# The comparison by edge reads its row of numbers from PSUM, and the scans read the seam flags from their table

## The chip, the cores and the metric

The kernel runs on one core of one Trainium2 chip. Its time is the device time of one execution in microseconds. Engines are written as the profile writes them: PE (TensorE), DVE (VectorE), ACT (ScalarE), POOL (GpSimd) and SP (SyncE). POOL cannot address PSUM, the accumulator memory beside TensorE; DVE and ACT read and write both PSUM and SBUF.

## The reference

A graph network over 6250 nodes of 128 features, 100000 edges, 8 heads of 16 features, 8 node types and 8 edge types, two layers deep. The edges come sorted by their destination. One layer, cut to what matters:

```
k, q, v = typed_linear(x, ntype, Wk / Wq / Wv)          # (6250, 8, 16)
kw = rel_apply(k[src], etype, Watt)
a  = (kw * q[dst]).sum(-1) * pri[:, etype].T / SQRT_D   # score by edge and head
ex = exp(a - segment_max(a, dst)[dst])
alpha = ex / (segment_sum(ex, dst)[dst] + 1e-16)
agg = segment_sum(alpha[..., None] * rel_apply(v[src], etype, Wmsg), dst)
out = silu(typed_linear(agg, ntype, Wa))                # then gate with x, layer norm
```

After two layers the result goes through one more linear and is added to x.

## The kernel before, in words

Three node stages and two edge stages run in turn. A node stage writes to HBM the queries (`node_q`) and, for each node and each edge type, a row of key and message features (`node_kv`, 256 floats). The change lies in the edge stage, `edge_stage`, which runs once per layer.

The 100000 edges make 782 tiles of 128 edges, in 56 batches of G = 14 tiles (the last has 12). Each engine has its program, and each runs a loop over steps, in which three batches are in flight: `new` (products of key and query), `mid` (softmax within the batch) and `old` (sums by destination). The order of work on an engine is the order in its `step`; semaphores tie the engines together.

- POOL only gathers. For each tile one indirect DMA (L1249) fetches the 128 rows of `node_kv` of the tile's edges into `rows`; there are three row buffers (U = 3), and a buffer is free when the sums of the batch three before are done. The wait for a batch's rows comes in two parts, the first 8 tiles and the rest.
- SP loads the window of queries of each tile (`qw`, L1230) and the edges' ranks within their window as a row (`rank_row`, L1223).
- DVE makes two one-hot matrices for each batch, 128 x 1792 elements each. `one_hot` (L1263, the comparison by row) compares `rank_row` with `number_ps`, one number per partition, which was copied into PSUM at the start of the stage. `one_hot_by_edge` (L1270, the comparison by edge) compares the ranks by edge (`tab["rank"]`, bf16, each repeated 128 times) with `c["row"]`, the numbers 0 to 127 as a row (float32), repeated for each tile. `products` (L1281) multiplies the gathered keys with the spread queries in PSUM, `scores` (L1286) sums over a head's features, `messages` (L1366) multiplies the messages with alpha in PSUM.
- The softmax of a batch is in `own_maxima` and `own_shares`. The scores stand transposed, one partition for each tile and head, 112 in all, 128 edges along it. Scans along the edges make maxima and sums by run of equal destination: L1297 and L1299 over the flags `seam` (0 within a run, -BIG at its ends), L1308 over `same` (1 or 0) and the exponentials, L1310 over `seam` again. The flags of all batches lie in a table, `tab["seam"]` (112 x 56 x 129, bf16). ACT's `flags(b)` copies one batch's part of it into `seam` (L1437) and makes `same` from it (L1438); both wait until `alpha` of the batch before is made, and `own_maxima` waits for both.
- ACT also makes the exponentials (L1445, L1452), copies the scales of a batch out of PSUM (L1457, semaphore `scale_sb`) and adds the sums into `acc` (`means`, L1426 and L1430).
- PE spreads the queries to the edges (L1489, into `ps_q`), transposes scores and alpha (L1500, L1513), and sums the messages by destination (L1478). `ps_a` and `ps_b` are one PSUM bank each of small things: `ps_b` holds `alpha_ps` (L1513) and `scale_ps` (L1522).

DVE's step, which sets where everything stands: products(new, 0); one_hot_by_edge(mid), own_maxima(mid); gains(old, 0); products(new, 1); one_hot(next); own_shares(mid); gains(old, 1); joined_tops, messages, joined_sums of mid; products(new, 2) and (new, 3); gains(old, 2); scores(new); gains(old, 3).

Of the kernel before, what the change touches and what calls it, by code (L numbers as in the profile page):

```python
# [19 lines left out]
BF16 = mybir.dt.bfloat16  # L20
I32 = mybir.dt.int32
ALU = mybir.AluOpType
ACT = mybir.ActivationFunctionType
AX = mybir.AxisListType

P = 128
# [3 lines left out]
H = 8  # L30
# [8 lines left out]
G = 14  # L39
GH = G * H  # L40
# [8 lines left out]
BIG = 1e30  # L49
# [1099 lines left out]
SIZES = (G,) * (B - 1) + (EDGE_TILES - (B - 1) * G,)  # L1149
BATCHES = len(SIZES)  # L1150
FIRST = tuple(sum(SIZES[:b]) for b in range(BATCHES + 1))
# [5 lines left out]
def edge_stage(nc, c, s, rows_in, spent, l, tab, scratch, acc, weights):  # L1157
# [10 lines left out]
    with ExitStack() as st:  # L1168
        sb = lambda n, sh, d=F32: st.enter_context(nc.sbuf_tensor(f"g{l}_{n}", sh, d))
# [5 lines left out]
        hot = [sb(f"hot{u}", [P, G, P]) for u in range(2)]  # L1175
        score = sb("score", [P, G, H])
        top, shifted, exp_t, total, alpha = (sb(n, [GH, P]) for n in ("top", "shifted", "exp_t", "total", "alpha"))
# [2 lines left out]
        before, joint, coeff, add = (sb(n, [H, G]) for n in ("before", "joint", "coeff", "add"))  # L1180
        below, grown, part, share = (sb(n, [H, 2, G]) for n in ("below", "grown", "part", "share"))
        whole = sb("whole", [H, G])
        seam = sb("seam", [GH, P + 1], BF16)
        same = sb("same", [GH, P + 1], BF16)
        scale = [sb(f"scale{u}", [P, 2, G]) for u in range(2)]
        gained = [sb(f"gained{u}", [P, FOUR]) for u in range(BANKS)]
# [3 lines left out]
        ps_a, ps_b = pb("ps_a", [P, 512]), pb("ps_b", [P, 512])  # L1190
        score_t, ends_ps = ps_a[0:GH, 0:P], ps_a[0:H, P:P + 4 * G]
        fwd, upto, number_ps = ps_a[0:GH, 2 * P:3 * P], ps_a[0:GH, 3 * P:4 * P], ps_a[:, 2 * P - 1:2 * P]
        inverse = fwd
        alpha_ps, scale_ps = ps_b[:, 0:GH], ps_b[:, P:P + 2 * G]
        first_top, last_top, first_sum, last_sum = (ends_ps[:, n * G:(n + 1) * G] for n in range(4))

        def over(body, more):
# [11 lines left out]
        def windows(engine, regs, b, g):  # L1209
            if g == 0:  # L1210
                at, n = FIRST[b] // G * NB, SIZES[b]
                engine.reg_load(regs[0:n], tab["w0"][0:1, at:at + n])
            return engine.snap(regs[g], min_val=0, max_val=N)

        with nc.Block(no_gpsimd_drain=True) as block:
# [39 lines left out]
            def _(dve):  # L1255
                v = nc.vector
# [8 lines left out]

                def one_hot_by_edge(b):
                    at, n = FIRST[b], SIZES[b]
                    if b >= 2:
                        dve.wait_ge(s["sums"], GROUP[b - 1])
                    v.tensor_tensor(hot[b % 2][:, 0:n, :], tab["rank"][:, at:at + n].rearrange("p (g o) -> p g o", o=1).to_broadcast([P, n, P]),  # L1270
                                    c["row"][:, :].rearrange("p (o r) -> p o r", o=1).to_broadcast([P, n, P]), ALU.is_equal).then_inc(s["hot"], 1)

                def products(b, k):
                    four = FOURS[b][k]
# [14 lines left out]
                def of_tiles(a, rows_):  # L1289
                    return c["tile_mask"][0:rows_, :].rearrange("p (o g) -> p o g", o=1).to_broadcast([rows_, 2, G]), \  # L1290
                        a[0:rows_, 0:P:P - 1].rearrange("p (a o) -> p a o", o=1).to_broadcast([rows_, 2, G])

                def own_maxima(b):
                    m = SIZES[b] * H
                    dve.wait_ge(s["score_t"], b + 1)
                    dve.wait_ge(s["flags"], 2 * b + 2)
                    v.tensor_tensor_scan(fwd[0:m, :], seam[0:m, 0:P], score_t[0:m, :], -BIG, ALU.add, ALU.max).then_inc(s["chain"], 1)  # L1297
                    dve.wait_ge(s["chain"], b * CHAIN + 1)
                    v.tensor_tensor_scan(top[0:m, ::-1], seam[0:m, 1:P + 1][:, ::-1], fwd[0:m, ::-1], -BIG, ALU.add, ALU.max).then_inc(s["chain"], 1)  # L1299
                    dve.wait_ge(s["chain"], b * CHAIN + 2)  # L1300
                    v.tensor_tensor(shifted[0:m, :], score_t[0:m, :], top[0:m, :], ALU.subtract).then_inc(s["shifted"], 1)  # L1301
                    mask, two = of_tiles(top, m)
                    v.tensor_tensor(ends[0:m, 0:2, :], mask, two, ALU.mult).then_inc(s["ends"], 1)

                def own_shares(b):
                    m = SIZES[b] * H
                    dve.wait_ge(s["exp_t"], b + 1)
                    v.tensor_tensor_scan(upto[0:m, :], same[0:m, 0:P], exp_t[0:m, :], 0.0, ALU.mult, ALU.add).then_inc(s["chain"], 1)  # L1308
                    dve.wait_ge(s["chain"], b * CHAIN + 3)
                    v.tensor_tensor_scan(total[0:m, ::-1], seam[0:m, 1:P + 1][:, ::-1], upto[0:m, ::-1], -BIG, ALU.add, ALU.max).then_inc(s["chain"], 1)  # L1310
                    dve.wait_ge(s["chain"], b * CHAIN + 4)
                    mask, two = of_tiles(total, m)
                    v.tensor_tensor(ends[0:m, 2:4, :], mask, two, ALU.mult).then_inc(s["ends"], 1)
                    v.reciprocal(inverse[0:m, :], total[0:m, :]).then_inc(s["chain"], 1)
                    dve.wait_ge(s["chain"], b * CHAIN + 5)
                    v.tensor_tensor(alpha[0:m, :], exp_t[0:m, :], inverse[0:m, :], ALU.mult).then_inc(s["alpha"], 1)  # L1316
# [86 lines left out]
                v.memset(tops[:, 0:1], -BIG).then_inc(s["zeroed"], 1)  # L1403
                v.memset(sums_of[:, 0:1], 0.0).then_inc(s["zeroed"], 1)
                v.tensor_copy(number_ps, c["number"][:, :]).then_inc(s["zeroed"], 1)
                dve.wait_ge(s["zeroed"], 4)
                one_hot(0)
                over(step, 2)

            @block.scalar  # L1410
            def _(act):
                a = nc.scalar
                regs = [act.alloc_register(f"act_window{l}_{k}") for k in range(G)]

                def means(b, k):

                    q = GROUP[b] + k
                    for n, g in enumerate(FOURS[b][k]):
                        w, tile = windows(act, regs, b, g), FIRST[b] + g
                        if n == 0:  # L1420
                            act.wait_ge(s["gained"], q + 1)
                        if tile == 0:
                            act.wait_ge(s["zeroed"], 4)
                        else:
                            act.wait_ge(s["copied"], tile)
                        a.activation(acc[:, bass.ds(w + 1, P - 1)], ps_sum[q % BANKS][:, n, 1:P], ACT.Copy).then_inc(s["copied"], 1)  # L1426
                        if tile > 0:
                            act.wait_ge(s["joined"], tile)
                        at = acc[:, bass.ds(w, 1)]
                        a.activation(at, at, ACT.Identity, scale=scale[b % 2][:, 0, g:g + 1], bias=gained[q % BANKS][:, n:n + 1]).then_inc(s["joined"], 1)  # L1430

                def flags(b):
                    m, first = SIZES[b] * H, FIRST[b] % G * H
                    if b >= 1:
                        act.wait_ge(s["alpha"], b)
                    of_batch = tab["seam"][first:first + m, FIRST[b] // G, :]
                    a.activation(seam[0:m, :], of_batch, ACT.Copy).then_inc(s["flags"], 1)  # L1437
                    a.activation(same[0:m, :], of_batch, ACT.Relu, bias=c["ones"][first:first + m, 0:1]).then_inc(s["flags"], 1)  # L1438

                def step(b):  # L1440
                    new, mid, old = in_flight(b)
                    has = lambda batch, k: batch is not None and k < len(FOURS[batch])
                    if mid is not None:
                        act.wait_ge(s["shifted"], mid + 1)
                        a.activation(exp_t[0:SIZES[mid] * H, :], shifted[0:SIZES[mid] * H, :], ACT.Exp).then_inc(s["exp_t"], 1)  # L1445
                    if has(old, 0):
                        means(old, 0)
                    if has(old, 1):
                        means(old, 1)
                    if mid is not None:  # L1450
                        act.wait_ge(s["below"], 2 * mid + 2)
                        a.activation(grown[:, :, 0:SIZES[mid]], below[:, :, 0:SIZES[mid]], ACT.Exp).then_inc(s["grown"], 1)  # L1452
                    if has(old, 2):
                        means(old, 2)
                    if mid is not None:
                        act.wait_ge(s["scale_ps"], mid + 1)
                        a.activation(scale[mid % 2][:, :, 0:SIZES[mid]], scale_ps[:, 0:2 * SIZES[mid]].rearrange("p (a g) -> p a g", a=2), ACT.Copy).then_inc(s["scale_sb"], 1)  # L1457
                    if has(old, 3):
                        means(old, 3)
                    if new is not None:  # L1460
                        flags(new)

                over(step, 2)
                act.wait_ge(s["joined"], EDGE_TILES)
# [130 lines left out]
```

## Time and profile before

| | us |
|---|---|
| median of 3 runs | 2901.67 |
| the three runs | 2899.59, 2951.75, 2901.67 |
| the profiled execution | 2899.21 |
| its span, first to last instruction | 2897.5 |
| POOL busy in the span | 2053.9 |
| DVE busy in the span | 2349.0 |

The profile is of one execution. The first edge stage lies between some 349 and 1400 us of the span, the second between some 1655 and 2715 us; the node stages lie before, between and after. Numbers of lines, as L1249, are those of the kernel before.

### The profile page before, as it was taken

The page shows a single profiled execution, that of the slowest core. Times are in us where ns is not written, and L with a number is a line of the kernel's source. Part 1 is how long each engine was busy: PE and PEld are TensorE (multiplying, and loading weights), DVE is VectorE, ACT ScalarE, POOL GpSimd, SP SyncE. Part 2 cuts the span into 40 slices and gives each one's busy share as a digit, 9 for nine tenths or more (in the row PEclk, how much of TensorE's full clock was granted, in tenths as well). Part 3 has the DMA queues.
Part 4 walks back from the last instruction along what each step waited for, and adds up shares of the span by engine and source line. Part 5 has one row for each costly group of instructions (what it writes and reads, how often), then busy time and mean ns, then how long its engine had stood idle before and what let it go on. Part 6 is the DMA issues. An engine that isn't in the chain of part 4 may idle for free. (4 is left out here: it accounts for less than half of the span.)

```text
span 2897.5 us, 49121 instructions
## 1 busy us (share of the span) xinstructions
PE 1773.6 (61%) x11035; PEld 1562.7 (54%) x11035; DVE 2349.0 (81%) x5620; ACT 1305.7 (45%) x4704; POOL 2053.9 (71%) x2030
## 2 busy tenths in 40 slices
PE   1967556666566666656677546566566655556566
PEld 1855445565555555555555445555555555555444
DVE  6977678888888888888678678888888888888587
ACT  0037524444444444444577624444444444444555
POOL 2736677777777777777377677777777777777276
PEclk8579867767777777777689867777777777776655
DMA  5548876555556656555277766565556655555311
GB/s 131 85 169 352 310 208 176 174 174 175 173 175 176 177 175 176 174 175 160 71 277 273 282 197 175 172 177 174 173 174 176 177 175 175 172 174 164 127 46 38
DMA packets 386054, 512.90 MB, mean 177 GB/s; under 512 B 74934, under 2 KB 297836, under 8 KB 373269
## 3 DMA queue, kind: packets, MB, share of 16 engines
q0 software_dynamic: 101952, 328.62, 35.7%
q1 hardware_dynamic: 274712, 179.39, 21.3%
q10 hardware_dynamic: 9104, 1.86, 0.3%
q8 instruction: 85, 1.39, 0.2%
q14 instruction: 201, 1.64, 0.2%
HBM read 382.63 MB, written 142.96 MB: 181 GB/s over the span
## 5 line engine op out<-in xcount | busy, mean ns | idle before, releaser
L1249 POOL DMA_INDIRECT g_rows<-node_kv,edge_key_sb x1564 | 1589.9, 1017 | 482.7 <-issue 469.5
L1426 ACT ACTIVATE acc<-g_ps_sum 128x127 f32 x1564 | 413.2, 264 | 682.3 <-DVE g_gained L1359 550.7
L1489 PE MATMUL g_ps_q<-g_qw,g_hot_t 128*128 128x128 f32 x3128 | 626.2, 362 | 53.7 <-DMA g_qw<-node_q 53.7
L1489 PEld LDWEIGHTS g_ps_q<-g_qw,g_hot_t 128*128 128x128 f32 x3128 | 584.0, 275 | 59.9 <-DMA g_qw<-node_q 54.9
L1430 ACT ACTIVATE acc<-acc,g_gained,g_scale x1564 | 599.9, 384 | 1.0 <-issue 0.2
L1478 PE MATMUL g_ps_sum<-g_hot,g_rows 128*128 128x128 f32 x3128 | 592.8, 359 | 0.0
L1478 PEld LDWEIGHTS g_ps_sum<-g_hot,g_rows 128*128 128x128 f32 x3128 | 571.3, 276 | 0.1
L1281 DVE TENSOR_TENSOR g_rows<-g_rows,g_ps_q 128x512 f32<-128x512 f32 (+1 forms) x446 | 264.4, 610 | 242.4 <-DMA g_rows<-node_kv,edge_key_sb 217.4
L1512 PE MATMUL g_ps_a<-g_ends,head_of_row 112*8 112x56 f32 x224 | 37.0, 263 | 608.5 <-DVE g_alpha L1316 608.5
L1512 PEld LDWEIGHTS g_ps_a<-g_ends,head_of_row 112*8 112x8 f32 x224 | 13.6, 88 | 626.8 <-issue 626.8
L1445 ACT ACTIVATE g_exp_t<-g_shifted 112x128 f32<-112x128 f32 x112 | 34.6, 309 | 508.8 <-DVE g_shifted L1301 505.2
L1286 DVE TENSOR_REDUCE g_score<-g_rows 128x112 f32<-128x1792 f32 x112 | 225.7, 2015 | 0.1
L1270 DVE TENSOR_TENSOR g_hot<-edge_rank_sb,row_iota 128x1792 f32<-128x1792 bf16 x112 | 225.6, 2014 | 0.0
L1263 DVE TENSOR_TENSOR g_hot_t<-g_rank_row,g_ps_a 128x1792 f32<-128x1792 bf16 x112 | 225.3, 2011 | 0.1
L1366 DVE TENSOR_TENSOR g_rows<-g_rows,g_ps_b 128x1792 f32<-128x1792 f32 x112 | 223.6, 1997 | 0.0
L1105 POOL DMA_INDIRECT n_ag<-node_agg,node_sum_row x112 | 109.2, 975 | 123.7 <-DMA node_agg<-n_agg 86.5
L1069 PE MATMUL n_wide<-bd,n_kv_t 32*128 32x256 f32 x1792 | 137.5, 422 | 78.6 <-DVE n_kv L882 49.5
L882 DVE COPY n_kv<-n_wide 128x512 f32<-128x512 f32 x224 | 143.8, 684 | 38.7 <-PE n_wide L1069 33.3
L979 ACT ACTIVATE n_kv<-n_wide 128x512 f32<-128x512 f32 x224 | 121.7, 596 | 88.2 <-PE n_wide L1069 74.5
L1109 POOL DMA_INDIRECT node_q<-n_q_sb,node_slot x112 | 110.6, 987 | 71.0 <-ACT n_q_sb L992 37.5
L1114 POOL DMA_INDIRECT node_kv<-n_kv,node_id x112 | 112.6, 1005 | 61.4 <-issue 31.1
L1069 PEld LDWEIGHTS n_wide<-bd,n_kv_t 32*128 32x128 f32 x1792 | 90.9, 196 | 104.3 <-ACT n_kv_t L986 90.9
(249 smaller groups left out, 2926.5 us busy)
## 6 DMA issues: line engine op xcount, KB each, us to landing
g_qw<-node_q SPq DMA_DIRECT2D x1564, 64.0 KB
g_rank_row<-edge_rank SPq DMA_DIRECT2D x110, 448.0 KB
g_rows<-node_kv,edge_key_sb POOLq DMA_INDIRECT x1564
node_agg<-n_agg SPq DMA_DIRECT2D x24, 256.0 KB, 2.1
node_rows<-node_x SPq DMA_DIRECT2D x2, 1792.0 KB
node_q<-l_blank_q SPq DMA_DIRECT2D x1, 3200.0 KB
node_q<-n_q_sb,node_slot POOLq DMA_INDIRECT x112
node_kv<-n_kv,node_id POOLq DMA_INDIRECT x112
```

The source lines that it names most:

```text
L882: v.tensor_copy(kv[i % KV][:, :, :, q * 32:(q + 1) * 32].rearrange("p r a f -> p a r f"), wide[:, q, :].rearrange("p (a r f) -> p a r f", ...
L1069: ins = t.matmul(wide[:, q, k * HALF_R:(k + 1) * HALF_R], kv_t[i % 2][at, k, :], bd[k][at, :, :].rearrange("p r f -> p (r f)"), start=True ...
L1249: g_.indirect_dma_start(out=rows[b % U][:, g, :], out_offset=None, in_=scratch["kv"][:, :], in_offset=bass.IndirectOffsetOnAxis(ap=tab["ke ...
L1263: v.tensor_tensor(hot_t[b % 2][:, 0:n, :].rearrange("p g e -> p (g e)"), rank_row[:, 0:n * P], number_ps.to_broadcast([P, n * P]), ALU.is_ ...
L1270: v.tensor_tensor(hot[b % 2][:, 0:n, :], tab["rank"][:, at:at + n].rearrange("p (g o) -> p g o", o=1).to_broadcast([P, n, P]), c["row"][:, ...
L1281: v.tensor_tensor(half, half, ps_q[(GROUP[b] + k) % BANKS][:, 0:len(four), :], ALU.mult).then_inc(s["prod"], 1)
L1286: v.reduce_sum(score[:, 0:n, :], rows[b % U][:, 0:n, 0:D].rearrange("p g (h d) -> p g h d", h=H), axis=AX.X).then_inc(s["score"], 1)
L1366: v.tensor_tensor(half, half, alpha_ps[:, 0:n * H].rearrange("p (g h o) -> p g h o", h=H, o=1).to_broadcast([P, n, H, HS]), ALU.mult).then ...
L1426: a.activation(acc[:, bass.ds(w + 1, P - 1)], ps_sum[q % BANKS][:, n, 1:P], ACT.Copy).then_inc(s["copied"], 1)
L1430: a.activation(at, at, ACT.Identity, scale=scale[b % 2][:, 0, g:g + 1], bias=gained[q % BANKS][:, n:n + 1]).then_inc(s["joined"], 1)
L1478: ins = t.matmul(ps_sum[q % BANKS][:, n, :], rows[b % U][:, g, D:2 * D], hot[b % 2][:, g, :], start=True, stop=True)
L1489: ins = t.matmul(ps_q[q % BANKS][:, n, :], hot_t[b % 2][:, g, :], qw[b % 2][:, g, :], start=True, stop=True)
```

## The change

The row of numbers `c["row"]` is copied once at the start of each edge stage into a free part of the PSUM bank `ps_b`, and `one_hot_by_edge` reads it there. From the second batch on, `one_hot_by_edge` waits for `scale_sb` of the batch before, since that bank is also written by PE and read by ACT. The scans L1297, L1299 and L1310 read the seam flags in `tab["seam"]`; the tile `seam` and ACT's copy into it (L1437) are gone, and the wait for ACT's flags, now one for each batch, stands ahead of the scan over `same` (L1308) in place of the first scan.

```diff
--- before.py
+++ after.py
@@ -1180,7 +1180,6 @@
         before, joint, coeff, add = (sb(n, [H, G]) for n in ("before", "joint", "coeff", "add"))
         below, grown, part, share = (sb(n, [H, 2, G]) for n in ("below", "grown", "part", "share"))
         whole = sb("whole", [H, G])
-        seam = sb("seam", [GH, P + 1], BF16)
         same = sb("same", [GH, P + 1], BF16)
         scale = [sb(f"scale{u}", [P, 2, G]) for u in range(2)]
         gained = [sb(f"gained{u}", [P, FOUR]) for u in range(BANKS)]
@@ -1191,7 +1190,7 @@
         score_t, ends_ps = ps_a[0:GH, 0:P], ps_a[0:H, P:P + 4 * G]
         fwd, upto, number_ps = ps_a[0:GH, 2 * P:3 * P], ps_a[0:GH, 3 * P:4 * P], ps_a[:, 2 * P - 1:2 * P]
         inverse = fwd
-        alpha_ps, scale_ps = ps_b[:, 0:GH], ps_b[:, P:P + 2 * G]
+        alpha_ps, scale_ps, row_ps = ps_b[:, 0:GH], ps_b[:, P:P + 2 * G], ps_b[:, 2 * P:3 * P]
         first_top, last_top, first_sum, last_sum = (ends_ps[:, n * G:(n + 1) * G] for n in range(4))
 
         def over(body, more):
@@ -1265,10 +1264,12 @@
 
                 def one_hot_by_edge(b):
                     at, n = FIRST[b], SIZES[b]
+                    if b >= 1:
+                        dve.wait_ge(s["scale_sb"], b)
                     if b >= 2:
                         dve.wait_ge(s["sums"], GROUP[b - 1])
                     v.tensor_tensor(hot[b % 2][:, 0:n, :], tab["rank"][:, at:at + n].rearrange("p (g o) -> p g o", o=1).to_broadcast([P, n, P]),
-                                    c["row"][:, :].rearrange("p (o r) -> p o r", o=1).to_broadcast([P, n, P]), ALU.is_equal).then_inc(s["hot"], 1)
+                                    row_ps.rearrange("p (o r) -> p o r", o=1).to_broadcast([P, n, P]), ALU.is_equal).then_inc(s["hot"], 1)
 
                 def products(b, k):
                     four = FOURS[b][k]
@@ -1293,10 +1294,9 @@
                 def own_maxima(b):
                     m = SIZES[b] * H
                     dve.wait_ge(s["score_t"], b + 1)
-                    dve.wait_ge(s["flags"], 2 * b + 2)
-                    v.tensor_tensor_scan(fwd[0:m, :], seam[0:m, 0:P], score_t[0:m, :], -BIG, ALU.add, ALU.max).then_inc(s["chain"], 1)
+                    v.tensor_tensor_scan(fwd[0:m, :], tab["seam"][0:m, b, 0:P], score_t[0:m, :], -BIG, ALU.add, ALU.max).then_inc(s["chain"], 1)
                     dve.wait_ge(s["chain"], b * CHAIN + 1)
-                    v.tensor_tensor_scan(top[0:m, ::-1], seam[0:m, 1:P + 1][:, ::-1], fwd[0:m, ::-1], -BIG, ALU.add, ALU.max).then_inc(s["chain"], 1)
+                    v.tensor_tensor_scan(top[0:m, ::-1], tab["seam"][0:m, b, 1:P + 1][:, ::-1], fwd[0:m, ::-1], -BIG, ALU.add, ALU.max).then_inc(s["chain"], 1)
                     dve.wait_ge(s["chain"], b * CHAIN + 2)
                     v.tensor_tensor(shifted[0:m, :], score_t[0:m, :], top[0:m, :], ALU.subtract).then_inc(s["shifted"], 1)
                     mask, two = of_tiles(top, m)
@@ -1305,9 +1305,10 @@
                 def own_shares(b):
                     m = SIZES[b] * H
                     dve.wait_ge(s["exp_t"], b + 1)
+                    dve.wait_ge(s["flags"], b + 1)
                     v.tensor_tensor_scan(upto[0:m, :], same[0:m, 0:P], exp_t[0:m, :], 0.0, ALU.mult, ALU.add).then_inc(s["chain"], 1)
                     dve.wait_ge(s["chain"], b * CHAIN + 3)
-                    v.tensor_tensor_scan(total[0:m, ::-1], seam[0:m, 1:P + 1][:, ::-1], upto[0:m, ::-1], -BIG, ALU.add, ALU.max).then_inc(s["chain"], 1)
+                    v.tensor_tensor_scan(total[0:m, ::-1], tab["seam"][0:m, b, 1:P + 1][:, ::-1], upto[0:m, ::-1], -BIG, ALU.add, ALU.max).then_inc(s["chain"], 1)
                     dve.wait_ge(s["chain"], b * CHAIN + 4)
                     mask, two = of_tiles(total, m)
                     v.tensor_tensor(ends[0:m, 2:4, :], mask, two, ALU.mult).then_inc(s["ends"], 1)
@@ -1403,7 +1404,8 @@
                 v.memset(tops[:, 0:1], -BIG).then_inc(s["zeroed"], 1)
                 v.memset(sums_of[:, 0:1], 0.0).then_inc(s["zeroed"], 1)
                 v.tensor_copy(number_ps, c["number"][:, :]).then_inc(s["zeroed"], 1)
-                dve.wait_ge(s["zeroed"], 4)
+                v.tensor_copy(row_ps, c["row"][:, :]).then_inc(s["zeroed"], 1)
+                dve.wait_ge(s["zeroed"], 5)
                 one_hot(0)
                 over(step, 2)
 
@@ -1420,7 +1422,7 @@
                         if n == 0:
                             act.wait_ge(s["gained"], q + 1)
                         if tile == 0:
-                            act.wait_ge(s["zeroed"], 4)
+                            act.wait_ge(s["zeroed"], 5)
                         else:
                             act.wait_ge(s["copied"], tile)
                         a.activation(acc[:, bass.ds(w + 1, P - 1)], ps_sum[q % BANKS][:, n, 1:P], ACT.Copy).then_inc(s["copied"], 1)
@@ -1430,12 +1432,10 @@
                         a.activation(at, at, ACT.Identity, scale=scale[b % 2][:, 0, g:g + 1], bias=gained[q % BANKS][:, n:n + 1]).then_inc(s["joined"], 1)
 
                 def flags(b):
-                    m, first = SIZES[b] * H, FIRST[b] % G * H
+                    m = SIZES[b] * H
                     if b >= 1:
                         act.wait_ge(s["alpha"], b)
-                    of_batch = tab["seam"][first:first + m, FIRST[b] // G, :]
-                    a.activation(seam[0:m, :], of_batch, ACT.Copy).then_inc(s["flags"], 1)
-                    a.activation(same[0:m, :], of_batch, ACT.Relu, bias=c["ones"][first:first + m, 0:1]).then_inc(s["flags"], 1)
+                    a.activation(same[0:m, :], tab["seam"][0:m, b, :], ACT.Relu, bias=c["ones"][0:m, 0:1]).then_inc(s["flags"], 1)
 
                 def step(b):
                     new, mid, old = in_flight(b)
```

## Rows read from the trace of the kernel before

**Rows 1.** The page: busy time of the engines, and the group of the gathers.
```profile
PE 1773.6 (61%) x11035; PEld 1562.7 (54%) x11035; DVE 2349.0 (81%) x5620; ACT 1305.7 (45%) x4704; POOL 2053.9 (71%) x2030
...
L1249 POOL DMA_INDIRECT g_rows<-node_kv,edge_key_sb x1564 | 1589.9, 1017 | 482.7 <-issue 469.5
```

**Rows 2.** Waits: total us, times, longest. Then the durations of L1249.
```profile
POOL g_rows L1249 <- issue: 469.5, 1535, 2.1
DVE g_rows L1281 <- DMA g_rows<-node_kv,edge_key_sb: 217.4, 110, 6.3
...
L1249 POOL DMA_INDIRECT g_rows<-node_kv,edge_key_sb x1564: 942/946/2730, 349.2 to 2687.6; - x196
```

**Rows 3.** Timeline, 602 to 625 us: start, duration, instruction, idle time before it.
```profile
602.39 0.69 DVE L1281 TENSOR_TENSOR g_rows<-g_rows,g_ps_q 128x512 f32<-128x512 f32 x1 [2.28 <-DMA g_rows<-node_kv,edge_key_sb]
603.00 2.02 DVE L1270 TENSOR_TENSOR g_hot<-edge_rank_sb,row_iota 128x1792 f32<-128x1792 bf16 x1
...
603.57 2.25 POOL L1249 DMA_INDIRECT g_rows<-node_kv,edge_key_sb  x1 [0.30 <-issue]
...
606.81 2.02 DVE L1263 TENSOR_TENSOR g_hot_t<-g_rank_row,g_ps_a 128x1792 f32<-128x1792 bf16 x1
607.38 0.95 POOL L1249 DMA_INDIRECT g_rows<-node_kv,edge_key_sb  x1 [0.30 <-issue]
...
608.63 0.95 POOL L1249 DMA_INDIRECT g_rows<-node_kv,edge_key_sb  x1 [0.30 <-issue]
608.74 0.43 DVE L1308 TENSOR_TENSOR_SCAN g_ps_a<-g_same,g_exp_t 112x128 f32<-112x128 bf16 x1
...
612.39 2.00 DVE L1366 TENSOR_TENSOR g_rows<-g_rows,g_ps_b 128x1792 f32<-128x1792 f32 x1
...
613.63 0.95 POOL L1249 DMA_INDIRECT g_rows<-node_kv,edge_key_sb  x1 [0.30 <-issue]
...
619.06 0.17 ACT L1457 ACTIVATE g_scale<-g_ps_b 128x28 f32<-128x28 f32 x1
...
619.89 0.95 POOL L1249 DMA_INDIRECT g_rows<-node_kv,edge_key_sb  x1 [0.30 <-issue]
...
620.89 0.69 DVE L1281 TENSOR_TENSOR g_rows<-g_rows,g_ps_q 128x512 f32<-128x512 f32 x1 [1.88 <-DMA g_rows<-node_kv,edge_key_sb]
...
621.49 2.02 DVE L1270 TENSOR_TENSOR g_hot<-edge_rank_sb,row_iota 128x1792 f32<-128x1792 bf16 x1
```

**Rows 4.** Timeline: the first and the last of the 110 stretched gathers.
```profile
382.75 2.02 DVE L1270 TENSOR_TENSOR g_hot<-edge_rank_sb,row_iota 128x1792 f32<-128x1792 bf16 x1
383.57 2.03 POOL L1249 DMA_INDIRECT g_rows<-node_kv,edge_key_sb  x1 [0.30 <-issue]
...
2684.41 2.02 DVE L1270 TENSOR_TENSOR g_hot<-edge_rank_sb,row_iota 128x1792 f32<-128x1792 bf16 x1
2684.80 2.45 POOL L1249 DMA_INDIRECT g_rows<-node_kv,edge_key_sb  x1 [0.30 <-issue]
```

**Rows 5.** VectorE's groups by shape, 360 to 2710 us.
```profile
L1281 DVE TENSOR_TENSOR g_rows<-g_rows,g_ps_q 128x512 f32<-128x512 f32 x336 | 228.0, 678 | 242.4 <-DMA g_rows<-node_kv,edge_key_sb 217.4 <-PE g_ps_q L1489 24.7 <-issue 0.3
...
L1297 DVE TENSOR_TENSOR_SCAN g_ps_a<-g_seam,g_ps_a 112x128 f32<-112x128 bf16 x110 | 46.5, 422 | 0.0
```

**Rows 6.** Line L1437's durations; ScalarE's wait ahead of its exponential, 600 to 1200 us.
```profile
L1437 ACT ACTIVATE g_seam<-seam_flags x112: 297/298/314, 348.5 to 2699.3; 112x129 bf16<-112x129 bf16 x110, 96x129 bf16<-96x129 bf16 x2
...
ACT g_exp_t L1445 <- DVE g_shifted L1301: 132.9, 33, 5.4
```

**Rows 7.** Timeline of VectorE at the start of the first edge stage.
```profile
355.23 0.15 DVE L1405 COPY g_ps_a<-number 128x1 f32<-128x1 f32 x1
...
372.37 0.69 DVE L1281 TENSOR_TENSOR g_rows<-g_rows,g_ps_q 128x512 f32<-128x512 f32 x1 [14.92 <-PE g_ps_q L1489]
```

**Rows 8.** Timeline: the one gather that began inside the scan L1308.
```profile
2672.07 0.43 DVE L1308 TENSOR_TENSOR_SCAN g_ps_a<-g_same,g_exp_t 112x128 f32<-112x128 bf16 x1
...
2672.23 1.02 POOL L1249 DMA_INDIRECT g_rows<-node_kv,edge_key_sb  x1 [0.31 <-issue]
```

## The prediction

> **What bounds the kernel now.** I begin with the table of engines and the group lines for the whole run [rows 1]. VectorE is the busiest engine by share, 81%, GpSimd is at 71%. A share doesn't say which of them sets the pace in a stage, so the next view is the list of waits [rows 2]. VectorE waited 217.4 us, 110 times, for the rows that GpSimd's gathers bring. Of GpSimd's own idle time before gathers, 482.7 us [rows 1], 469.5 are "issue", 0.306 us for each of 1535 gathers: the fixed gap between two of its instructions. It waits for nobody, and VectorE waits for it. So through both edge stages GpSimd's chain of gathers sets the end, and VectorE has about 217.4 / 110 = 1.98 us to spare in each batch of 14 edge tiles.
>
> A gather takes 0.946 us in the median and up to 2.73 us [rows 2]. Their sum is 1589.9 us; 1564 gathers of the median would be 1564 x 0.946 = 1479.5 us. So **110.4 us** of the run are gathers that took longer than the rest. The timeline of a batch [rows 3] shows which. The gathers follow one another at 1.25 us (607.38, 608.63) except for one per batch: 2.25 us from 603.57. It began while VectorE was in the comparison by edge of L1270 (603.00 to 605.02) and ended 0.80 us after it. The first and the last of 110 such pairs stand in [rows 4]: the comparison from 382.75 ends at 384.77, the gather at 385.60; the one from 2684.41 ends at 2686.43, the gather at 2687.25. Each time the gather ends some 0.8 us behind the comparison, wherever it had begun. There are 112 comparisons, and the last of each stage runs after the last gather.
>
> Is it this instruction, or any long one of VectorE's? The comparison by row, L1263, is as long (2.02 us both), its type and shape are the same, and its second operand is in PSUM. During it the gather from 607.38 takes 0.95 us [rows 3]. The messages, L1366, take 2.00 us and also have one input in SBUF and one in PSUM; the gather that starts in them, at 613.63, takes 0.95 us. The 110 stretched gathers are used up by L1270. What sets L1270 apart is that both of its inputs lie in SBUF.
>
> A rule of the Trainium skill bears on this, and it points both ways (SBUF — State Buffer, section "Who interferes with whom"). It states that a VectorE instruction with two SBUF inputs contends with a GpSimd instruction that reads SBUF, which is what [rows 3] and [rows 4] look like. The same section lists tensor_tensor among the operations that did not stall a DMA of GpSimd's, and infers that generating descriptors needs the write interface, which tensor_tensor leaves free; by that the change would give nothing. The gathers of 2.25, 2.03 and 2.45 us beside L1270 speak against the inference, and I keep it as a rival below.
>
> **The change part by part.**
>
> (1) The comparison by edge reads its row of numbers out of PSUM. It then has one SBUF input, like L1263, and by the argument above no gather waits for it: 110.4 us go. All of it lies on GpSimd's chain, so all of it comes off the end, as long as nothing else takes over the pace. A batch's gathers then take 14 x 1.25 = 17.5 us in place of 18.5 (620.89 - 602.39 between two batches, [rows 3]). VectorE's own chain is 18.5 - 1.98 = 16.5 us a batch, so it still waits, about 1.0 us per batch.
>
> (2) What the comparison costs with a PSUM operand isn't in the trace. The nearest rows: L1263 reads one PSUM value repeated, 2.02 us for 1792 elements [rows 3]; L1281 reads 512 PSUM elements side by side in 0.678 us [rows 5], which for 1792 gives at most 3.5 x 0.678 = 2.37 us. I take 2.02, unchanged, by L1263. Even 2.37 lies inside the 1.0 us that VectorE still has, so this costs nothing; without that cover it would be 0.35 x 112 = 39 us at the worst.
>
> (3) The new wait ahead of the comparison: it needs ScalarE's copy of the scales of the batch before (L1457). Behind it on VectorE stand the comparison, both maximum scans and everything else of that batch; behind those, ScalarE's exponential and TensorE's alpha transpose. In [rows 3] that copy is over at 619.23, the comparison began at 621.49, of which 1.88 us were the wait for rows. If that wait shrinks by 1.0, the comparison comes at 620.5, still 1.3 us after the copy. With no wait for rows at all it would be 619.6, still after it. It costs nothing; a wait that outlasts this cover would cost a batch only what it takes beyond the 1.0 us that VectorE has to spare.
>
> (4) The scans read the flags from the table: same partitions, same type, same length, so 0.42 us each as now [rows 5]. ScalarE's copy, 0.298 us x 112 = 33 us, goes [rows 6]. ScalarE now waits 132.9 / 33 = 4.0 us per batch for VectorE ahead of its exponential [rows 6], so this only lengthens that wait. The wait for the flags moves from the first scan to the third; ScalarE makes them in the step before, one instruction earlier than now, so a wait that comes later holds nothing that is queued behind it (own_shares and what follows).
>
> (5) One copy of the row into PSUM at the start of a stage, 128 elements. The one-element copy L1405 takes 0.15 us [rows 7]; 127 more elements at L1281's 0.678 us for 512 add 0.17, so about 0.3 us. It stands ahead of the first comparison by row, and VectorE's next instruction after that waits 14.9 us for TensorE [rows 7]. Hidden, twice; without the cover 0.6 us.
>
> (6) What gets given back. With the stall gone, the gathers fall at other moments of VectorE's work, and there is one more instruction of some length with both inputs in SBUF: the scan L1308, 0.43 us, over "same" and the exponentials. Once in [rows 8] a gather starts inside it (2672.23, scan 2672.07 to 2672.50) and takes 1.02 us in place of 0.946: 0.075 us. The scan comes 6.35 us after the batch's first product (608.74 - 602.39), that is five gathers on, 5 x 1.25 = 6.25. So one begins inside it when the first product comes some 0.8 to 1.15 us after a gather's start; 620.89 - 619.89 = 1.00 in the second batch of [rows 3], and the place varies with the landing of the rows. Bounds: 0 if it never falls there, and if always, and at its start, 0.30 us x 110 = 33 us. I take the measured 0.075 x 110 = 8 us. The other instructions of a batch with two SBUF inputs (L1303, L1313 and some of joined_tops and joined_sums) have 14 or 28 elements per partition in place of 128 or 1792, and bring less.
>
> **Sum.** The profiled execution took 2899.2 us, its span 2897.5. 2899.2 - 110.4 + 8 = **2796.8**. The profiled run is 2.5 us below the median of the three (2901.67), and the fastest of the three is 2.1 us below it, so the two stand for the same time; I say **2797**.
>
> **The rivals.**
>
> A: The stretch is not of the two SBUF inputs, or the new form takes the same thing, so it stays. For it: L1270 always comes at the same place, just after the first products, so that its place could be the cause, or its first operand, which stays in SBUF with each number repeated 128 times. Against: L1263 and L1366. The time stays at 2899, at most a few us off. The skill's inference on tensor_tensor (same page and section) would end here too.
>
> B: The short scans take over more of the stall than in (6), each time near its 0.30 us: 2899.2 - 110.4 + 33 = 2822. For it: the gathers shift against VectorE by a whole stall. Against: the one measured case is 0.075.
>
> C, slower than before: PSUM is read at the pace of the scans. L1297 takes 0.42 us for 128 elements per partition [rows 5]; 1792 at that pace are 5.9 us. It would sit on VectorE in the middle of the batch: 16.5 - 2.0 + 5.9 = 20.4 us against 18.5, so 1.9 x 110 = +209 us, 3108. The comparison slows the kernel from 4.0 us on, where VectorE's chain passes 18.5. Against: a scan's pace is that of its recurrence, and L1366 and L1281 read PSUM at 1.1 and 1.3 us per 1000 elements [rows 3, 5].
>
> D: Something else becomes the bound between 16.5 and 18.5 us a batch, such as the landing of rows under a 6% denser traffic or the wait of (3), and half the gain stays: 2899.2 - 55 = 2844. Against: apart from "issue" GpSimd is idle for 482.7 - 469.5 = 13.2 us in all 1564 gathers [rows 1, 2], so nothing else is near it now.
>
> **How the numbers follow.** Forecast as summed, with (6) between 0 and about 15 us: 0.80. A 0.07, B 0.07, C 0.02, D 0.04. The range runs from 2784, the sum with nothing given back and a few us of run-to-run difference, to 2824, B's end; it leaves A, C and D out, 0.13, and some for sizes off. Faster by over 2% means below 2843, and 2% is about what a measurement of this kernel can tell from no change: forecast and B, and half of D, 0.89. Within 2%: A and the rest of D, 0.09. Slower: 0.02.
>
> **What would show it.** The longest gathers come down from 2.73 to under 1.3 us, their sum from 1589.9 to about 1488; VectorE's wait for rows from 217.4 to some 115 us; the comparison by edge stays at 2.02 us with its start behind L1457 by over 1 us; the line of ScalarE's copy is gone and its wait for VectorE grows by as much. The forecast is wrong if gathers still last about 2 us beside the comparison (A), if the gathers that grow now lie beside L1308 (B), if the comparison is longer than 3 us (C), or if VectorE's wait for rows is gone and GpSimd waits for TensorE in its place (D).

## The result and the profile after

The changed kernel took 2797.76 us (median of 10 runs, 2793.79 to 2850.75). The kernel before, over ten runs of which the three in its table are the first, has a median of 2950.6 us (2894.49 to 2954.94). Some executions of either kernel are disturbed and take about 50 us longer, six of those ten before and three of the ten after, so the two medians can't be set against each other, and the ratio is made from the others: **0.9643, with a 95% interval of 0.9628 to 0.9658**. The profiled execution took 2795.05 us against 2899.21, its span 2793.3 against 2897.5: 104.2 us less. The forecast from the profile was 102.4 less.

The page of the changed kernel, with the groups of the gathers, the products and the comparison by edge (busy us, mean ns of one, idle time before it and what ended it); lines have moved a little, L1249 is now L1248, L1270 is L1271, L1281 is L1282, L1263 is L1262 and L1308 is L1309:

```profile
PE 1738.2 (62%) x11035; PEld 1530.0 (55%) x11035; DVE 2349.0 (84%) x5622; ACT 1284.9 (46%) x4592; POOL 1945.3 (70%) x2030
...
L1248 POOL DMA_INDIRECT g_rows<-node_kv,edge_key_sb x1564 | 1481.7, 947 | 482.7 <-issue 466.4
...
L1282 DVE TENSOR_TENSOR g_rows<-g_rows,g_ps_q 128x512 f32<-128x512 f32 (+1 forms) x446 | 264.2, 610 | 139.7 <-DMA g_rows<-node_kv,edge_key_sb 115.1
...
L1271 DVE TENSOR_TENSOR g_hot<-edge_rank_sb,g_ps_b 128x1792 f32<-128x1792 bf16 x112 | 225.1, 2010 | 1.1 <-ACT g_scale L1457 1.1
```

VectorE is as busy as before to a tenth of a microsecond, 2349.0 us. GpSimd is 108.6 us less busy, and 108.2 of these are the gathers: 1589.9 us in [rows 1], 1481.7 now, with the same 482.7 us of idle time between them. This is what to see here: the engine with the highest share has done nothing faster, and the kernel is 3.6% shorter.

The gathers' durations (shortest, median, longest), and the waits of the changed kernel (total us, times, longest):

```profile
L1248 POOL DMA_INDIRECT g_rows<-node_kv,edge_key_sb x1564: 942/946/1143, 348.7 to 2581.2; - x196
```

```profile
POOL g_rows L1248 <- issue: 466.4, 1525, 2.1
...
DVE g_rows L1282 <- DMA g_rows<-node_kv,edge_key_sb: 115.1, 96, 5.5
```

The median gather is what it was in [rows 2], 0.946 us; the longest fell from 2.73 to 1.14. VectorE's wait for rows fell from 217.4 to 115.1 us, by nearly as much as the gathers.

The timeline of one batch, the stretch that answers to [rows 3]:

```profile
607.08 0.17 ACT L1457 ACTIVATE g_scale<-g_ps_b 128x28 f32<-128x28 f32 x1
...
608.20 0.69 DVE L1282 TENSOR_TENSOR g_rows<-g_rows,g_ps_q 128x512 f32<-128x512 f32 x1 [1.17 <-DMA g_rows<-node_kv,edge_key_sb]
608.50 0.95 POOL L1248 DMA_INDIRECT g_rows<-node_kv,edge_key_sb  x1 [0.30 <-issue]
608.80 2.02 DVE L1271 TENSOR_TENSOR g_hot<-edge_rank_sb,g_ps_b 128x1792 f32<-128x1792 bf16 x1
609.75 0.95 POOL L1248 DMA_INDIRECT g_rows<-node_kv,edge_key_sb  x1 [0.30 <-issue]
...
611.00 0.95 POOL L1248 DMA_INDIRECT g_rows<-node_kv,edge_key_sb  x1 [0.30 <-issue]
```

The gather from 609.75 starts in the middle of the comparison (608.80 to 610.82) and takes 0.95 us, where the one in [rows 3] took 2.25; the next follows 1.25 us later. The comparison stands 1.55 us behind the end of ScalarE's copy of the scales (607.25), so the new wait is passed at once in this batch.

### The profile page after: what moved, and what is told of

Its sections match the earlier page's. It is cut to its first block and busy times, and to the rows that moved or that the text cites. A ratio compares the mean times of both kernels' runs of the same rounds, so it can differ in the third digit from the quotient of the medians.

```text
span 2793.3 us, 49119 instructions
## 1 busy us (share of the span) xinstructions
PE 1738.2 (62%) x11035; PEld 1530.0 (55%) x11035; DVE 2349.0 (84%) x5622; ACT 1284.9 (46%) x4592; POOL 1945.3 (70%) x2030
## 5 line engine op out<-in xcount | busy, mean ns | idle before, releaser
L1248 POOL DMA_INDIRECT g_rows<-node_kv,edge_key_sb x1564 | 1481.7, 947 | 482.7 <-issue 466.4
L1489 PE MATMUL g_ps_q<-g_qw,g_hot_t 128*128 128x128 f32 x3128 | 615.8, 357 | 51.7 <-DMA g_qw<-node_q 51.7
L1489 PEld LDWEIGHTS g_ps_q<-g_qw,g_hot_t 128*128 128x128 f32 x3128 | 573.5, 271 | 58.0 <-DMA g_qw<-node_q 52.9
L1478 PE MATMUL g_ps_sum<-g_hot,g_rows 128*128 128x128 f32 x3128 | 574.1, 351 | 0.8 <-ACT acc L1432 0.8
L1478 PEld LDWEIGHTS g_ps_sum<-g_hot,g_rows 128*128 128x128 f32 x3128 | 550.5, 267 | 1.1 <-ACT acc L1432 1.0
L1282 DVE TENSOR_TENSOR g_rows<-g_rows,g_ps_q 128x512 f32<-128x512 f32 (+1 forms) x446 | 264.2, 610 | 139.7 <-DMA g_rows<-node_kv,edge_key_sb 115.1
L1445 ACT ACTIVATE g_exp_t<-g_shifted 112x128 f32<-112x128 f32 x112 | 34.7, 309 | 426.6 <-DVE g_shifted L1301 426.6
L1271 DVE TENSOR_TENSOR g_hot<-edge_rank_sb,g_ps_b 128x1792 f32<-128x1792 bf16 x112 | 225.1, 2010 | 1.1 <-ACT g_scale L1457 1.1
L1262 DVE TENSOR_TENSOR g_hot_t<-g_rank_row,g_ps_a 128x1792 f32<-128x1792 bf16 x112 | 225.2, 2011 | 0.5 <-DMA g_rank_row<-edge_rank 0.4
L1109 POOL DMA_INDIRECT node_q<-n_q_sb,node_slot x112 | 110.4, 985 | 71.0 <-ACT n_q_sb L992 37.5
```

The source lines that it names most:

```text
L1248: g_.indirect_dma_start(out=rows[b % U][:, g, :], out_offset=None, in_=scratch["kv"][:, :], in_offset=bass.IndirectOffsetOnAxis(ap=tab["ke ...
L1262: v.tensor_tensor(hot_t[b % 2][:, 0:n, :].rearrange("p g e -> p (g e)"), rank_row[:, 0:n * P], number_ps.to_broadcast([P, n * P]), ALU.is_ ...
L1282: v.tensor_tensor(half, half, ps_q[(GROUP[b] + k) % BANKS][:, 0:len(four), :], ALU.mult).then_inc(s["prod"], 1)
L1478: ins = t.matmul(ps_sum[q % BANKS][:, n, :], rows[b % U][:, g, D:2 * D], hot[b % 2][:, g, :], start=True, stop=True)
L1489: ins = t.matmul(ps_q[q % BANKS][:, n, :], hot_t[b % 2][:, g, :], qw[b % 2][:, g, :], start=True, stop=True)
```

## The experiments

**1. The operand alone.** The kernel before, with only the comparison by edge changed:

```diff
-                                    c["row"][:, :].rearrange(...)
+                                    row_ps.rearrange(...)
```

> The kernel before with one part of the change alone: the comparison by edge reads its row from PSUM (with the copy at the start of the stage and the wait for ScalarE's scales); ScalarE's copy of the flags and the scans over the copied tile stay. Theory T (only an instruction of VectorE with both inputs in SBUF holds a gather back): the whole gain, ratio 0.964 to the kernel before, some 2795 us in an undisturbed run; the sum of the gathers near 1482 us. Theory S (the scans and ScalarE's missing copy bring part of it): less, by up to 112 x 0.3 = 33 us.

Measured: ratio 0.9643 (0.9621 to 0.9665), profiled at 2795.4 us. The group of its gathers:

```profile
L1249 POOL DMA_INDIRECT g_rows<-node_kv,edge_key_sb x1564 | 1481.5, 947 | 482.8 <-issue 466.2 <-PE g_ps_sum L1481 11.6 <-POOLq L750 5.0
```

The whole gain: the sum of the gathers is within 0.2 us of the changed kernel's 1481.7.

**2. The scans alone.** The changed kernel, with the comparison by edge back on SBUF and without its new wait:

```diff
-                    if b >= 1:
-                        dve.wait_ge(s["scale_sb"], b)
...
-                                    row_ps.rearrange(...)
+                                    c["row"][:, :].rearrange(...)
```

> The other part alone: the scans read the flags in their table and ScalarE's copy is gone, while the comparison by edge reads its row from SBUF, without the wait for the scales. Theory T: no gain, ratio 1.00, some 2897 us, 110 stretched gathers and a sum of the gathers near 1590 us. Theory S: a gain of up to 33 us, ratio 0.99.

Measured: ratio 0.9996 (0.9985 to 1.0007). The durations of its gathers:

```profile
L1248 POOL DMA_INDIRECT g_rows<-node_kv,edge_key_sb x1564: 942/946/2762, 348.3 to 2688.6; - x196
```

The stall is all there (sum 1590.7 us). ScalarE's 33 us of copying are worth nothing that can be measured; 22.6 us of them come back as its wait ahead of the exponential (527.8 us in this run, against 505.2 in the kernel before).

**3. The same stall at another place.** In the changed kernel the comparison by row takes its number from SBUF:

```diff
-rank_row[:, 0:n * P], number_ps.to_broadcast([P, n * P]),
+rank_row[:, 0:n * P], c["number"][:, 0:1].to_broadcast([P, n * P]),
```

> The changed kernel, in which the other long comparison, by row, takes its number per partition from SBUF in place of PSUM, so that it has two SBUF inputs, 4.4 us after the batch's first product. Theory T: the stall comes back at this place, about as long: some 1.0 to 1.1 us in each of about 110 batches, 2900 to 2915 us, and the stretched gathers end 0.8 us behind this comparison. Rival A (it was the place in the step, or the ranks by edge repeated 128 times): no stretched gathers, ratio 0.964.

Measured: ratio 1.0044 (1.0024 to 1.0064), profiled at 2910.2 us. The group of its gathers, and the timeline of one batch:

```profile
L1248 POOL DMA_INDIRECT g_rows<-node_kv,edge_key_sb x1564 | 1596.5, 1021 | 482.6 <-issue 470.3 <-PE g_ps_sum L1478 7.3 <-POOLq L750 5.0
```

```profile
604.87 2.01 DVE L1271 TENSOR_TENSOR g_hot<-edge_rank_sb,g_ps_b 128x1792 f32<-128x1792 bf16 x1
605.86 0.95 POOL L1248 DMA_INDIRECT g_rows<-node_kv,edge_key_sb  x1 [0.30 <-issue]
...
608.68 2.02 DVE L1262 TENSOR_TENSOR g_hot_t<-g_rank_row,number 128x1792 f32<-128x1792 bf16 x1
...
609.61 1.90 POOL L1248 DMA_INDIRECT g_rows<-node_kv,edge_key_sb  x1 [0.30 <-issue]
```

The stall has moved with the two SBUF inputs: the gather that starts inside the comparison by row now ends at 611.51, 0.81 us after it, and the one inside the comparison by edge takes 0.95. Neither the place in the step nor the ranks repeated 128 times is needed for it, and rival A falls.

One rival is left by these three experiments: that any long instruction of VectorE without an operand in PSUM holds a gather, with one input or two. The trace of the kernel before settles it. The sum over a head's features, L1286, reads one tile in SBUF and writes to SBUF:

```profile
616.92 2.02 DVE L1286 TENSOR_REDUCE g_score<-g_rows 128x112 f32<-128x1792 f32 x1
...
617.39 0.95 POOL L1249 DMA_INDIRECT g_rows<-node_kv,edge_key_sb  x1 [0.30 <-issue]
```

216 gathers of that trace start while such a sum runs, and none of them takes more than 0.96 us. It takes the second SBUF input.

**4. The comparison in four pieces.** In the changed kernel, the comparison by edge with both inputs in SBUF again, without the new wait, as four instructions in place of one:

```diff
+                    cuts = [0, 4, 8, 11, n]
+                    for lo, hi in zip(cuts, cuts[1:]):
+                        ins = v.tensor_tensor(hot[b % 2][:, lo:hi, :], ...)
```

> The comparison by edge with both inputs in SBUF as before, but in four instructions of 4, 4, 3 and 3 tiles (some 0.68 and 0.54 us each); flags and scans as changed. Theory T1 (a gather is held until the one instruction that runs ends): the stall falls to about 0.33 us a batch, worked out from where the gathers start; sum of gathers near 1479.5 + 37 = 1517, time some 2832 us. Theory T2 (instructions back to back hold it until the last has ended): the stall grows with the 0.4 us that the pieces add, to 1.3 us a batch, sum near 1625, some 2935 us. Theory T3 (a slowing in proportion to the overlap): about as long as in the kernel before, 2897 us.

Measured: ratio 0.9747 (0.9719 to 0.9776), median 2827.76 us. The group of its gathers and one batch of its timeline (the four pieces in one row):

```profile
L1248 POOL DMA_INDIRECT g_rows<-node_kv,edge_key_sb x1564 | 1514.9, 969 | 482.7 <-issue 464.9 <-PE g_ps_sum L1480 12.8 <-POOLq L750 5.0
```

```profile
613.27 2.23 DVE L1272 TENSOR_TENSOR g_hot<-edge_rank_sb,row_iota 128x512 f32<-128x512 bf16 x4
...
613.97 1.41 POOL L1248 DMA_INDIRECT g_rows<-node_kv,edge_key_sb  x1 [0.30 <-issue]
```

The sum is 1514.9 - 1479.5 = 35.4 us above that of the median gather, where 37 were expected of T1. The second piece, by itself, is this row:

```profile
613.87 0.69 DVE L1272 TENSOR_TENSOR g_hot<-edge_rank_sb,row_iota 128x512 f32<-128x512 bf16 x1
```

The gather from 613.97 started inside it and ends at 615.38, 0.82 us after its end (614.56) and before the last piece is over (615.50). So a gather waits for the end of the instruction that runs, not for the end of VectorE's stretch of such work. VectorE works 249 us on the pieces against 226 on the whole comparisons, and the kernel is still 2.5% faster than before: a cure where no PSUM is left, worth seven tenths of this one.

**5 and 6. How much VectorE has to spare.** The changed kernel with one and with three more comparisons of four tiles per batch, into tiles that nobody reads:

```diff
+                        v.tensor_tensor(spare[u][:, :, :], tab["rank"][:, at:at + FOUR]..., row_ps..., ALU.is_equal)
```

> The changed kernel with one more comparison of four tiles by VectorE in each batch, into a tile that nobody reads (one SBUF input, the other in PSUM, 128 x 512, about 0.62 us at its place behind the comparison by edge). Theory T (GpSimd's gathers set the pace, VectorE waits 115.1 / 110 = 1.05 us a batch for rows): hidden but for the ends of the two stages, 2796 to 2799 us, VectorE's wait for rows falls to some 50 us. Rival (VectorE is already at the bound in part of the batches): in proportion, up to 112 x 0.62 = 69 us more, 2863 us.

> The changed kernel with three more such comparisons in each batch, into three tiles that nobody reads, about 1.85 us. Theory T: the 1.05 us that VectorE waited are used up, and the rest shows in full: 0.8 us x 110 = 88 us and some 3 us at the ends, about 2886 us; VectorE no longer waits for rows in most batches, and GpSimd begins to wait for TensorE's sums. Rival (VectorE at the bound already): 112 x 1.85 = 207 us, some 3000 us; rival (more slack than the waits show): no change, 2796 us.

Measured on one chip with the next run: one more, ratio 0.9627 (0.9612 to 0.9642) to the kernel before; three more, 0.9909 (0.9894 to 0.9924); the changed kernel itself 0.9626. So one more costs nothing that can be measured, and three more cost 0.9909 / 0.9626 - 1 = 2.9%, 82 us at 2795, where 88 to 91 were expected. Waits of the run with one more, then of the run with three more:

```profile
DVE g_rows L1286 <- DMA g_rows<-node_kv,edge_key_sb: 50.2, 69, 5.9
```

```profile
POOL g_rows L1249 <- PE g_ps_sum L1482: 115.8, 149, 1.4
```

With one more, VectorE's wait for rows falls from 115.1 to 50.2 us, 0.6 us a batch, and the time stays. With three more 8.1 us of it are left, in 2 waits, and GpSimd waits 115.8 us for TensorE's sums to free a row buffer, where it waited 11.3: the pace has passed to VectorE's chain. The rival in proportion would have had 69 and 207 us.

**7. The changed kernel again.**

> The changed kernel as it is, once more, beside the kernel before on this chip: ratio 0.964, 2796 us in an undisturbed run.

Measured: ratio 0.9626 (0.9612 to 0.9639), median 2800.49 us against 2910.09 for the kernel before. On this chip the kernel before is 0.3% slower than on that of experiments 1 to 4 (2901.75), and the changed kernel 0.1% slower than under the result.

## Why the prediction was right or wrong

**What bounds the kernel: held.** GpSimd's chain of gathers set the end of the edge stages, with VectorE waiting for it: experiments 5 and 6 find the 1.0 us per batch that was read from the waits.

**(1) The operand: held.** 110.4 us of stretched gathers were to go, and the gathers' sum fell by 108.2. That two inputs in SBUF are the cause is shown by experiments 1 to 3. The Trainium skill (SBUF — State Buffer, section "Who interferes with whom") states that a VectorE instruction with two SBUF inputs contends with a GpSimd instruction that reads SBUF, and the same page, in "SBUF: two separate sides", that the one that starts first has the shared ports for its whole instruction. For VectorE experiments 3 and 4 agree, with 1.90 us beside a whole comparison and 1.41 beside a piece; a gather that starts first doesn't hold them so: the one from 608.63 in [rows 3] takes 0.95 us, and the scan L1308, 0.11 us behind it, its usual 0.43. What the first section infers, that tensor_tensor leaves the generation of descriptors alone, doesn't carry over to these gathers: 1590.7 against 1481.7 us. Which part of a gather is held, its reading of the 128 indices in SBUF or the making of its descriptors, no run separates.

**(2) to (5): held in their cost, not in every sign.** The comparison takes 2010 ns where 2014 stood and 2.02 us were forecast. The new wait of (3) held VectorE twice, 1.1 us in all, each time ahead of the last comparison of a stage; the 1.0 us to spare that were to cover it are gone there. What it cost there is made up for: in the kernel before, VectorE waited just behind that comparison for ScalarE's flags, 1.0 us in two waits, and it no longer does:

```profile
2700.04 0.42 DVE L1297 TENSOR_TENSOR_SCAN g_ps_a<-g_seam,g_ps_a 96x128 f32<-96x128 bf16 x1 [0.65 <-ACT g_same L1438]
```

```profile
2593.78 1.75 DVE L1271 TENSOR_TENSOR g_hot<-edge_rank_sb,g_ps_b 128x1536 f32<-128x1536 bf16 x1 [0.53 <-ACT g_scale L1457]
```

(Kernel before, then after.) The scans took 0.42 us from the table, the copy of (5) 0.29, and experiment 2 measures the part of the scans and of ScalarE at nothing. The sign that ScalarE's wait for VectorE grows by the 33 us of its copy failed: it fell from 505.2 to 426.6 us. The shorter batches outweigh the missing copy: with the copy still there, in experiment 1, it is 401.3.

**(6), what is given back, was mis-sized.** It was priced at 0.075 us in every batch, 8 us, with 0.30 us for a hit at the worst, from the one case of [rows 8]; the trace of the kernel before has a second, at 1367.29, of 1.01 us. Three pairs of rows of the changed kernel's timeline show what a gather and the scan L1309 cost each other:

```profile
404.24 0.43 DVE L1309 TENSOR_TENSOR_SCAN g_ps_a<-g_same,g_exp_t 112x128 f32<-112x128 bf16 x1
404.28 1.13 POOL L1248 DMA_INDIRECT g_rows<-node_kv,edge_key_sb  x1 [0.30 <-issue]
...
614.55 0.43 DVE L1309 TENSOR_TENSOR_SCAN g_ps_a<-g_same,g_exp_t 112x128 f32<-112x128 bf16 x1
...
614.75 0.97 POOL L1248 DMA_INDIRECT g_rows<-node_kv,edge_key_sb  x1 [0.30 <-issue]
...
667.31 0.48 DVE L1309 TENSOR_TENSOR_SCAN g_ps_a<-g_same,g_exp_t 112x128 f32<-112x128 bf16 x1
667.32 0.95 POOL L1248 DMA_INDIRECT g_rows<-node_kv,edge_key_sb  x1 [0.30 <-issue]
```

Started 0.04 us after the scan a gather takes 0.18 us more, started 0.20 after it 0.02 more, so how much it takes goes by its place. Only 27 of the 112 scans stretch a gather, by 0.11 us on average and 3.0 us in all; the sum of all gathers is 1481.7 - 1479.5 = 2.2 us above that of the median, not 8. The worst case was 0.20 us, which in each of 110 batches would be 22 us, so rival B's 33 us were out of reach as well: behind this scan a gather ends after 0.74 us (404.28), not the 0.8 that the bound of 0.30 went by.

**"All of it comes off the end" failed by 4 us.** The gathers gave 108.2 us, the span only 104.2. The comparison by edge of the last batch started 2697.6 - 2687.6 = 10.0 us after the last gather in the kernel before ([rows 2] and the line below), and 2593.8 - 2581.2 = 12.6 us after it in the changed one; 0.53 of the 12.6 are the wait shown above.

```profile
L1270 DVE TENSOR_TENSOR g_hot<-edge_rank_sb,row_iota x112: 1747/2018/2086, 382.8 to 2697.6; 128x1792 f32<-128x1792 bf16 x110, 128x1536 f32<-128x1536 bf16 x2
```

```profile
L1271 DVE TENSOR_TENSOR g_hot<-edge_rank_sb,g_ps_b x112: 1755/2014/2020, 381.4 to 2593.8; 128x1792 f32<-128x1792 bf16 x110, 128x1536 f32<-128x1536 bf16 x2
```

Behind the last gather VectorE's own chain sets the pace. Ahead of the last batch's first products it waited for rows in the kernel before, and in the changed one it comes to them late and does not wait:

```profile
2683.80 0.69 DVE L1281 TENSOR_TENSOR g_rows<-g_rows,g_ps_q 128x512 f32<-128x512 f32 x1 [1.53 <-DMA g_rows<-node_kv,edge_key_sb]
```

```profile
2579.18 0.68 DVE L1282 TENSOR_TENSOR g_rows<-g_rows,g_ps_q 128x512 f32<-128x512 f32 x1
```

So the gathers end sooner by the stall of the last batches, and VectorE does not end sooner by as much. From the last gather to the end of the span it is 2793.3 - 2581.2 = 212.1 us, before 2897.5 - 2687.6 = 209.9: 2.2 us given back at the end of the second stage. A term for the ends of the two stages, some 2 us each, was missing. That the first stage gives back as much was read from the trace in the same way and not tried by itself. The two misses, 5.8 us too much in (6) and 4 us left out here, nearly cancel; that 102.4 us were forecast and 104.2 came is owed to that, and is luck.

**The base of the sum failed: "the two stand for the same time".** The forecast took the profiled execution and the median of three runs, 2901.67 us, for the time of the kernel before, and put the third run, 2951.75, aside without a word. Over ten runs the median is 2950.6, as told under the result, 51.4 us above the profiled execution. The medians of the two kernels lie 152.8 us apart, and no step of the working gives that; the working gives 102.4 between profiled executions, where 104.2 were measured. That the changed kernel's own median, 2797.76, fell beside the 2797 of the forecast is luck in this respect: the same misjudgment of some 50 us on its side would have put it near 2848, beyond the 2824 at which the range ends. A forecast from one profile should say against which of the runs shown it stands.

## What to carry to other kernels

Before costing an engine's work, ask who waits for whom: here the engine with 81% had slack and the one with 71% set the pace. Look for instructions whose longest is far above their median, and for what stands beside them on another engine; VectorE instructions with two SBUF inputs beside GpSimd's indirect DMAs are such a pair, cured by one operand in PSUM or, in part, by shorter instructions. Then work out how much the next engine has to spare, since a cure is worth no more than that, and add the ends of the stage, where it has nothing to spare.

## What the runs showed of the hardware

- A gather stretched by a comparison of VectorE's with two SBUF inputs ends about 0.8 us after that instruction, wherever in it the gather began (0.80, 0.83, 0.82 and 0.81 us in [rows 3], [rows 4] and experiment 3), and with work in pieces it gets through between two of them. Behind the scan it is 0.74 us (404.28 above).
- One SBUF input does not stretch a gather, whether the other is in PSUM (L1271, 0.95 us) or there is no other (L1286, 0.95 us).
- It goes the other way too, for little: where the gather starts within 0.02 us of the scan, the scan is longer, 0.48 us in place of 0.43 (667.31 above), and the gather keeps its 0.95.
- A PSUM operand costs VectorE nothing here: 2010 ns on average, against 2014 from SBUF, for 1792 elements per partition.
